# Expert weights in six places, the one-hot in bfloat16, and the shared expert's products on VectorE

**Profile.** The page is one execution under the profiler, slowest core; times in us unless marked ns, Lnnn a source line. Parts: engine busy times, 40 slices in busy tenths (PEclk is TensorE's granted clock), DMA queues, the critical chain, the costliest instruction groups (busy, mean ns, idle before and its releaser), DMA issues.

```text
span 479.6 us, 7526 instructions
## 1 busy us (share of the span) xinstructions
PE 406.8 (85%) x2821; PEld 261.9 (55%) x2821; DVE 294.8 (61%) x613; ACT 166.3 (35%) x300; POOL 153.4 (32%) x234
## 2 busy tenths in 40 slices
PE   1489994787859786789998869999999999899995
PEld 1378874733435443468886634455555545465553
DVE  1759997589915545552537778888889823332212
ACT  1221230131436443400110124677767785311110
POOL 0667899327983220411021070022101231110000
PEclk9999996588959999999999968999999999999999
DMA  6693111200019999842162130434223000000101
GB/s 196 196 288 118 57 55 55 81 8 0 1 49 275 269 263 251 222 122 80 34 175 57 35 84 18 132 103 94 68 62 85 3 3 1 1 1 0 44 0 44
DMA packets 38538, 43.53 MB, mean 91 GB/s; under 512 B 4804, under 2 KB 34920, under 8 KB 38504
## 3 DMA queue, kind: packets, MB, share of 16 engines
q1 hardware_dynamic: 35936, 40.65, 30.6%
q0 software_dynamic: 800, 2.10, 1.5%
q10 hardware_dynamic: 1768, 0.33, 0.4%
HBM read 36.55 MB, written 6.32 MB: 89 GB/s over the span
## 4 chain that ended last, share of the span: by engine, by line
PE 55%; DMA 13%; POOL 13%; DVE 11%; issue 3%; ACT 3%; SPq 0%; DVEq 0%; POOLq 0%; ACTq 0%
DMA WG<-in_L_ffn_w_gate_up_dram 10%; PE PS L1043 8%; PE PS L1012 7%; PE PS L1085 7%; PE PS L1226 6%; PE PS L1189 6%; PE PS L1070 5%; PE PS L962 3%; DMA X<-in_x_dram 2%; PE PS L1038 2%; POOL SA L435 2%; DVE MX L1462 2%; POOL R L496 2%; PE PS L1102 1%; POOL SA L497 1%
## 5 line engine op out<-in xcount | busy, mean ns | idle before, releaser
L1462 DVE TENSOR_REDUCE MX<-PS 128x2 f32<-128x512 f32 x128 | 85.8, 711 | 13.6 <-PE PS L1012 13.3
L713 ACT ACTIVATE R<-PS 128x1024 f32<-128x1024 f32 x64 | 65.4, 1024 | 42.0 <-PE PS L1070 41.6
L1043 PE MATMUL PS<-R 128*128 128x256 bf16 x384 | 47.5, 277 | 0.0
L1012 PE MATMUL PS<-R 72*128 72x256 bf16 x192 | 38.8, 287 | 6.0 <-DVE MX L1462 5.8
L1085 PE MATMUL PS<-R 128*32 128x256 f32 x512 | 41.1, 394 | 1.4 <-ACT R L723 1.0
L1043 PEld LDWEIGHTS PS<-R 128*128 128x128 bf16 x384 | 37.9, 99 | 6.0
L416 POOL TENSOR_TENSOR RSB<-RSA,MH 128x2 f32<-128x2 f32 (+2 forms) x20 | 14.2, 712 | 73.2 <-issue 37.5
L558 POOL TENSOR_TENSOR X<-X,R 128x256 f32<-128x256 f32 x8 | 5.8, 726 | 94.1 <-ACT R L736 94.1
L962 PE MATMUL PS<-WG,R 128*64 128x352 f32 x128 | 24.1, 497 | 13.3 <-DMA WG<-in_L_ffn_w_gate_up_dram 12.8
L1226 PE MATMUL PS<-WG,R 128*128 128x256 f32 x128 | 31.6, 391 | 1.3 <-DVE R L1629 1.2
L1629 DVE TENSOR_TENSOR R<-PS,R 128x512 f32<-128x512 f32 x16 | 11.0, 690 | 34.1 <-ACT R L780 34.1
(11 more groups left out here) (237 smaller groups left out, 792.8 us busy)
## 6 DMA issues: line engine op xcount, KB each, us to landing
WG<-in_L_ffn_w_gate_up_dram SPq DMA_DIRECT2D x16, 704.0 KB, 12.0
WD<-in_L_ffn_w_down_dram SPq DMA_DIRECT2D x16, 352.0 KB
R<-kparts_d SPq DMA_DIRECT2D x48, 96.0 KB
R<-qparts_d SPq DMA_DIRECT2D x36, 96.0 KB
R<-kpad_d SPq DMA_DIRECT2D x1, 2048.0 KB, 7.7
kparts_d<-SA SPq DMA_DIRECT2D x8, 192.0 KB, 2.2
qparts_d<-WD SPq DMA_DIRECT2D x4, 384.0 KB, 3.5
SA<-qparts_d SPq DMA_DIRECT2D x12, 96.0 KB
```

The costliest lines, as they stand in the source:

```text
L713: act.activation(PX[:, G % 4].rearrange("p h m n -> p (h m n)"), PS[:, 2 * (G % 2):2 * (G % 2) + 2, :].rearrange("p a n -> p (a n)"), ACT. ...
L1012: last = pe.matmul(PS[:, 4 + H % 2, m * L:m * L + L], QST[b % NST][0:NT, h, m * P:m * P + P], KST[b % NST][0:NT, h, :], start=True, stop=True)
L1043: last = pe.matmul(o, OHT[:, k, b * P:b * P + P], Y[:, k, s, :], start=False, stop=(k == KT0 - 1 and s == 2))
L1462: dve.tensor_reduce(MX[:, H % NH, :], PS[:, 4 + H % 2, :].rearrange("p (m n) -> p m n", m=LB), AX, ALU.max).then_inc(s_max, 1)
```

**Timings so far.**

| | us |
|---|---|
| median of three runs | 492.45 |
| the three runs | 486.09, 492.45, 495.4 |
| profiled execution, its time | 481.56 |
| profiled execution, its span | 479.6 |
| around the span | 1.96 |
| mean granted TensorE clock | 0.943 of full speed |

**Reference program.**

```python
topk_w, topk_idx = jax.lax.top_k(probs, K)            # K = 6, T = 1024 tokens, E = 32
oh = jax.nn.one_hot(flat_e, E, dtype=jnp.int32)
pos = take_along_axis(cumsum(oh, axis=0) - 1, flat_e[:, None], axis=1)[:, 0]
valid = pos < C                                        # C = 48
slot = jnp.where(valid, flat_e * C + pos, E * C)
buf = zeros((E * C + 1, h)).at[slot].set(x[tok_idx])
gu = einsum('ech,ehf->ecf', xb, w_gate_up)             # per expert 256 x 352
act = silu(g) * u
yb = einsum('eci,eih->ech', act, w_down)               # per expert 176 x 256
out = einsum('tk,tkh->th', topk_w, yflat[slot].reshape(T, K, h))
gu_s = x @ ws_gate_up                                  # the shared expert, for all tokens
out = out + silu(gs) * us @ ws_down
```

**Change tried.** Six places for pairs instead of three: three more lie in columns 896 to 8191 of `R2`, where the turned one-hot goes later. Pairs 0 to 5 take places 0 to 5; pairs 6 to 15 take places 0, 1, 2, 5, 0, 1, 2, 0, 1, 2. SP loads pairs 3 to 5 as soon as the convolution is done, and the loop begins at pair 6. Turning the one-hot moves from two pairs ahead to pairs 7 to 14, two turns in each (`TURN0`). The one-hot is compared in bfloat16, with the pair's number as the innermost index, so that the 128 slots of one pair now lie 16 elements apart. The small tiles of the routing move from column 0 of `R2` to 8192. The shared expert's products and the parts of the routing weights move from GpSimd to VectorE; ScalarE keeps only the tanh; units 3 to 5 of the shared expert go behind the index product and into the first two pairs.

The sizes, places and banks:

```diff
+NPL = 2 * NPAIR
+TURN0 = 7
-        IOT = sb("IOT", [P, CAP], F32)
+        IOT = sb("IOT", [P, CAP, KT0], BF16)
-        OH = R1[:, :].bitcast(BF16).rearrange("p (b e c) -> p b e c", b=B, e=E0)
+        OH = R1[:, :].bitcast(BF16).rearrange("p (b f c k) -> p b f c k", b=B, f=2, c=SLOTC)
+        PLACE = [(WG[:, 2 * i:2 * i + 2, :, :], WD[:, 2 * i:2 * i + 2, :, :]) for i in range(NPAIR)] \
+            + [pair_place(r2(896 + PAIRW * i, PAIRW)) for i in range(NPAIR)]
+        PLACED = [k if k < NPL else (0, 1, 2, 5, 0, 1, 2, 0, 1, 2)[k - NPL] for k in range(KT0)]
+        LAST = [max((j for j in range(k) if PLACED[j] == PLACED[k]), default=None) for k in range(KT0)]
+        PK = sb("PK", [P, B, 2, KT0], BF16)
+        SHB = (2, 4, 6, 2, 6, 6)
```

On SP:

```diff
+            sp.wait_ge(conv_done, NH)
+            sp.wait_ge(z_done, NH)
+            for k in range(NPAIR, NPL):
+                load_up(k)
+                load_down(k)
             sp.wait_ge(ln_ok, LN3)
             sp.dma_start(rows_d.ap()[1:T + 1, :].rearrange("(b s) l -> s b l", b=B), XN[:, :, :])\
-            for k in range(NPAIR, KT0 + 1):
+            for k in range(NPL, KT0 + 1):
                 if k < KT0:
-                    sp.wait_ge(gu_pe, k - NPAIR + 1)
+                    sp.wait_ge(gu_pe, LAST[k] + 1)
                     load_up(k)
-                if k > NPAIR:
-                    sp.wait_ge(y_pe, k - NPAIR)
+                if k > NPL:
+                    sp.wait_ge(y_pe, LAST[k - 1] + 1)
                     load_down(k - 1)
```

On GpSimd (the six units and the parts of the routing weights go):

```diff
-                    pool.iota(IOT[:, :], [[1, CAP]], base=0, channel_multiplier=0,
+                    pool.iota(IOT[:, :, :], [[1, CAP], [0, KT0]], base=0, channel_multiplier=0,
...
-            shared(0)
-            shared(1)
```

On ScalarE:

```diff
             def shared(u):
...
-                act.activation(THS[0:m, u % 2, :], PS[0:m, b0, :], ACT.Tanh, scale=0.5).then_inc(act_step, 1)
-                act.activation(SGT[0:m, u % 2, :], PS[0:m, b0, :], ACT.Copy, scale=0.5)
-                act.activation(SUP[0:m, u % 2, :], PS[0:m, b0 + 1, :], ACT.Copy)
-                act.activation(THS[0:m, u % 2, :], THS[0:m, u % 2, :], ACT.Copy, bias=1.0).then_inc(sh_th, 1)
+                act.activation(THS[0:m, u % 3, :], PS[0:m, SHB[u], :], ACT.Tanh, scale=0.5).then_inc(sh_th, 1)
```

On TensorE, after the counting; then the index product; then `up(k)`; then the loop over the pairs:

```diff
             last.then_inc(pos_pe, 1)
-            for u in range(2, 6):
-                shared(u)
+            shared(2)
...
-                                     OH[:, b, 2 * k:2 * k + 2, :].rearrange("p e c -> p (e c)"),
+                                     OH[:, b, :, :, k].rearrange("p f c -> p (f c)"),
                                      RH[:, b, k, :], start=(b == 0 and k == 0), stop=True, skip_group_check=True)
             last.then_inc(ix_pe, 1)
+            shared(3)
...
                 if k >= 2:
                     pe.wait_ge(as_ok, k - 1)
+                else:
+                    pe.wait_ge(sh_act, 4)
...
             for k in range(KT0):
                 up(k)
+                if k < 2:
+                    shared(4 + k)
                 if k >= 1:
                     at_turn(k - 1)
                 if k + 1 < KT0:
                     xb_turn(k + 1)
-                if k + 2 < KT0:
-                    oh_turn(k + 2)
+                if k >= TURN0 and 2 * (k - TURN0) < KT0:
+                    oh_turn(2 * (k - TURN0))
+                    oh_turn(2 * (k - TURN0) + 1)
                 if k >= 1:
                     down(k - 1)
```

On VectorE, the unit's two products; then the comparison, with the parts of the weights behind its first block and unit 0 behind its fifth; then the units behind the indices and in the loop:

```diff
+            def shared(u):
+                dve.wait_ge(sh_th, u + 1)
+                done(dve.scalar_tensor_tensor(out=THS[0:m, u % 3, :], in0=THS[0:m, u % 3, :], scalar=1.0,
+                                              in1=PS[0:m, b0, :], op0=ALU.add, op1=ALU.mult))
+                dve.scalar_tensor_tensor(out=SA[0:m, f, n2 * 512:n2 * 512 + 512], in0=THS[0:m, u % 3, :], scalar=0.5,
+                                         in1=PS[0:m, b0 + 1, :], op0=ALU.mult, op1=ALU.mult).then_inc(sh_act, 1)
...
+            dve.wait_ge(kp_out, 64 * QC)
             for b in range(B):
-                dve.tensor_tensor(OH[:, b, :, 0:CAP], bc(PK[:, b, :], [P, E0, CAP], 2),
-                                  bc(IOT[:, :], [P, E0, CAP], 1), ALU.is_equal).then_inc(oh_ok, 1)
+                dve.tensor_tensor(OH[:, b, :, 0:CAP, :], bc(PK[:, b], [P, 2, CAP, KT0], 2),
+                                  bc(IOT[:, :, :], [P, 2, CAP, KT0], 1), ALU.is_equal).then_inc(oh_ok, 1)
+                if b == 0:
+                    done(dve.tensor_tensor(EX.rearrange(fl), EX.rearrange(fl), VL, ALU.mult))
+                    done(dve.tensor_copy(part[0], w))
+                    done(dve.tensor_tensor(w, w, part[0], ALU.subtract))
+                    done(dve.tensor_copy(part[1], w))
+                    dve.tensor_tensor(part[2], w, part[1], ALU.subtract).then_inc(rh_ok, 1)
+                if b == 4:
+                    shared(0)
...
+            for u in range(1, 4):
+                shared(u)
             for k in range(KT0):
                 silu(k)
-                if k == 1:
-                    dve.wait_ge(sh_act, 6)
+                if k < 2:
+                    shared(4 + k)
                 if k >= 1:
                     yout(k - 1)
```

More of the change, by code:

```diff
@@ L237, in build @@
             "ld_ctx", "ld_x", "ld_ssm", "ld_w", "ld_enc", "ld_g", "ld_sh"))
-        ld_up = [sem(f"ld_up{i}") for i in range(NPAIR)]
-        ld_down = [sem(f"ld_down{i}") for i in range(NPAIR)]
+        ld_up = [sem(f"ld_up{i}") for i in range(NPL)]
+        ld_down = [sem(f"ld_down{i}") for i in range(NPL)]
         kpad_out, ld_tt, const_ok, kpad_ok = (sem(n) for n in ("kpad_out", "ld_tt", "const_ok", "kpad_ok"))
@@ L488, in _ @@
                 root(2 * c, 2 * c + 2)
[L491 to L495, removed]
-                done(pool.tensor_tensor(SGT[0:m, u % 2, :], SGT[0:m, u % 2, :], THS[0:m, u % 2, :], ALU.mult))
-                pool.tensor_tensor(SA[0:m, f, n2 * 512:n2 * 512 + 512], SGT[0:m, u % 2, :], SUP[0:m, u % 2, :],
-                                   ALU.mult).then_inc(sh_act, 1)
-                pool.wait_ge(sh_act, u + 1)
-            shared(0)
-            shared(1)
-            pool.wait_ge(vl_ok, 1)
-            done(pool.tensor_tensor(EX, EX, VL.rearrange("p (b e) -> p b e", b=B), ALU.mult))
-            w = EX.rearrange("p b (k e) -> p (b k) e", e=2)
-            part = [RH[:, :, :, 2 + 2 * s:4 + 2 * s].rearrange("p b k e -> p (b k) e") for s in range(3)]
-            done(pool.tensor_copy(part[0], w))
-            done(pool.tensor_tensor(w, w, part[0], ALU.subtract))
-            done(pool.tensor_copy(part[1], w))
-            pool.tensor_tensor(part[2], w, part[1], ALU.subtract).then_inc(rh_ok, 1)
-            pool.wait_ge(rh_ok, 1)
-            shared(2)
-            shared(3)
-            shared(4)
             pool.wait_ge(ix_ok, 1)
@@ L904, in shared @@
                 f0, m = SHF[f]
-                if u >= 2:
-                    pe.wait_ge(sh_th, u - 1)
+                if u >= 3:
+                    pe.wait_ge(sh_act, {3: 1, 4: 3, 5: 5}[u])
                 for half in range(2):
                     for k in range(LB):
-                        last = pe.matmul(PS[0:m, 2 + 2 * (u % 2) + half, :],
+                        last = pe.matmul(PS[0:m, SHB[u] + half, :],
                                          SHW[:, k, half * SH + f0:half * SH + f0 + m],
```

66 lines of the change are left out of this document (34 added, 32 removed).

**Effect.** Change in run time: -3.4%.

The changed kernel takes 472.44 us (median of 4, 471.88 to 473.65) against 493.92 for the kernel before in the same measurement: ratio 0.966, 95% interval 0.955 to 0.977. Measured a second time, on another chip, it takes 470.91 (6 runs, 467.01 to 472.47) against 489.06, 0.9645 (0.9592 to 0.9697). The profiled execution took 473.65 us, its span 471.5.

What follows compares the result with a forecast made beforehand. It took up-weight transfers (4.66 us a pair against 3.22 of work) to bound the experts, VectorE's routing and GpSimd's products the way there. -3.7 - 6.2 + 0.7 - 5.2 = -14.4 gave 467.2 profiled, 478.0 median; range 466 to 491.

Steps and rivals of the forecast that it cites:

- GpSimd out of the routing: VectorE's routing operations ahead of the first comparison run without GpSimd beside them: -3.7 us.
- The comparison: VectorE's eight one-hot comparisons in bfloat16, 1.14 us each; with added operations the stretch takes 13.0 against 19.16: -6.2 us.
- T: End of the last index matmul on TensorE: 133.43 us in the kernel before, foretold at 123.5.
- no faster comparison: Rival at VectorE's one-hot comparisons: they stay at 1.90 us each, +6.1, giving 484.1 us; chance 0.12.
- The spread weight loads: Rival at TensorE's index product and turns: loads of spread columns cost 190 ns, +22.5, giving 500.5 us; chance 0.06.
- the prediction's signs of being wrong: Index matmuls lagging comparisons; weight waits at pairs 6 to 8; units 3 to 5 at 7 us; turns pacing pairs 7 to 14.
- From T to the first pair: From the last index matmul to `up(0)`, with unit 3 (4.5) now between: 7.0 us against 6.28, +0.7.
- the rival of the low clock: Rival around the index product's end: units 3 to 5 run at the lower clock, +10.6, giving 488.6 us; chance 0.08.
- Loading ahead: Expert stage with pairs 3 to 5 loaded early: 64.9 us instead of 70.1, -5.2, transfers setting the later pace.
- Turning late: Sixteen turns moved into pairs 7 to 14: 3.8 us of TensorE a pair against 4.66 of transfer, so hidden.
- The counting constant: GpSimd's longer constant of 768 numbers costs 2.8 to 4.2 us, taken as hidden; +2.4 kept for the range.
- The rival of the runs that wait longer for transfers: Rival in the expert stage: the runs' extra 10.9 us lie in its thirteen transfers, giving 473.0 us; chance 0.14.

Runs made afterwards that it cites:

- the float32 run: Changed kernel with both comparison inputs in float32 again, in the new layout; 475.61 us, ratio 0.9725 to the kernel before.
- the second profile: Profile of the changed kernel run once more without an edit; 470.91 us, ratio 0.9645 to the kernel before.
- its second profile: Profile of the kernel before, run once more without an edit; 485.8 us (12 runs), ratio 0.9995 to itself.

**Why the prediction was right or wrong.**

**GpSimd out of the routing: right.** -3.7 foretold, -3.67 measured. With GpSimd put back, four operations lost 3.05 us (0.84, 0.83, 0.66 and 0.72).

**The comparison: right in direction, mis-sized.** The term was 1.14 us each, from the cast as nearest row; it measured 0.952, and the stretch with its added operations ends earlier, T at 121.7 for 123.5. Nor is all of the gain the comparison's: of the 11.5 us between 19.16 and 7.6, some 5 are there without bfloat16 (14.0 in the float32 run). I put them down to GpSimd's operations, gone from beside the comparisons, whose company the prediction priced only ahead of them. No run puts them back there; it is argued from both kernels without them taking 1.75, whatever the layout. The cast has one input, the comparison two; it was no row to price it by. What neither the prediction nor its rival saw is the condition. In float32 with the new layout it is 1.75, in bfloat16 with the stride of 0 innermost 1.75, with both 0.95. The rival "no faster comparison" argued from the output's type; no row of the kernel before shows either condition.

The Trainium skill, "VectorE: DVE Perf Modes", section "The perf-mode tier table", gave the price better: the estimate from its figures is 7.7 us for the eight, measured 7.6, so that the measurement decides for it against my 9.1.

**The spread weight loads: the cost is real, at a third of the rival's price.** They go every 64 to 65 ns, not 190. I called anything up to 70 ns hidden, which is the comparison of 1.14 us divided by 16; against the comparison as it is, 0.952, the limit is 59. So the index product, 1.04 us a block, lags behind the comparisons, which end at 120.23, and T is about 1 us later than it could be: the first of the prediction's signs of being wrong. The rival was right that columns 32 bytes apart cost more and wrong in the figure.

The Trainium skill, "Advanced Engine Details and Errata", section "SBUF Cachelines", has accesses that meet a new 16-byte line each time pay a penalty; these runs agree that such loads cost more, and give it as 35 ns a load here.

**From T to the first pair: mis-sized.** 7.0 foretold, 8.7 measured in one profile and 7.2 in the other. The wait of `up(0)` in it is 1.96, under the 3 that would have broken the sum; it is for VectorE, whose second product of unit 3 ends at 130.26. Unit 3 was put at 4.5 and took 6.64 and 5.15, at the lower clock for most of it; the rival of the low clock was half right, with 2.9 and 0.4 us over the three units instead of 10.6, because units 4 and 5 ran at full clock or nearly so.

**Loading ahead: right sum, wrong reason.** The stage was to take 64.9 us and took 66.4 and 64.7; from `up(0)` to `up(15)` 59.7, and took 61.1 and 58.5 in the two profiles. "The first finds an empty queue, 6 us; the other six follow at 4.66, 28; TensorE needs less" is the step that failed. By the prediction's own figures TensorE needs 1.4 for the rest of pair 5, 2.7 for pair 6 and 8 x 3.8 for the next eight, 34.5 us against 34 of transfers: I did not add them up. And 2.7 was too little: a pair without turns takes 3.09, since a short wait for ScalarE fills what the turn had filled. So the two limits lie within 1 us of each other, and "no wait for weights before pair 9, then some 1 us in each" became one wait of 0.58 at pair 15, and none in the second profile.

**Turning late: "hidden" was wrong.** Under TensorE's pace the two turns cost 0.66 us a pair (3.75 against 3.09), and a second pair of turns 1.01. So the pace of pairs 7 to 14 is set with the turns in it, another of the prediction's signs. What the end would gain without any turns was not tried; with the transfers so near I take it to be little.

**The counting constant: right that it is hidden.** It took 1.01 us, not 2.8 to 4.2, and GpSimd still waits 0.80 for TensorE behind it. The scan starts at 104.57, where it was 104.70.

**The sum.** -14.4 was foretold for the profiled execution; the end of the stage gained 13.05 in the first pair of profiles and 16.6 in the second, and the medians 21.5 and 18.2. That the first lies so near the sum is in part luck: T came 1.8 us sooner than foretold, and the way from there to the first pair took 1.7 more. The profile that the sum was made against, 481.56, lay below every later median of that kernel (485.8 to 489.15), and the carry over of a difference to the median supposes that both kernels stand alike above their profiles. The changed one doesn't: its profiles of 473.65 and 468.45 lie on both sides of its medians. Where the kernel before spends the 4 to 8 us more in most of its runs is known for one execution only: its second profile, 485.13, has 0.7 us of its 3.6 up to `up(15)` and 2.9 behind, with the last layer's beginning at a granted clock of 0.74. The rival of the runs that wait longer for transfers, 473.0, came closest, but nothing here shows its mechanism, and that profile speaks against it.

**What to carry to other kernels.**

Where two limits lie close together, add up both over the same stretch before naming one; the gains of two halves of a change need not add up there, and doubling one suspected cost (the turns, +8.1 us) tells in one run which limit holds. A layout that makes one engine fast is paid for on the engine that reads it: size the reader's price against the new, faster pace, not the old. A profile that is shorter than most of its kernel's runs is a poor base for a sum that is compared with medians.

**What the hardware showed that was not expected.**

A VectorE comparison of two bfloat16 inputs ran at half the time (0.952 for 1.75 us, 1536 elements) only when both inputs also had real neighbours along the innermost run; one input repeated there by a stride of 0 put it back to 1.751, the float32 time.

Beside GpSimd's products an operation of 0.42 us on VectorE took 1.08 to 1.26, and each of the four ended 0.27 to 0.28 us after GpSimd's product did, as if VectorE had stood still until then. The scan that began 0.05 us before such a product kept its 0.69.

The granted clock was 0.50 in the stretch from 118 us to T in both profiles of the changed kernel, and filler matmuls did not raise it.
